# First layer of a two-layer network: the order of h, y and mid on TensorE, tile by tile or two tiles at a time

### What does this kernel compute?

```python
# layer 0, conditioning: h, then y
W = W_sess[session_ids]; b = b_sess[session_ids]
h = gelu(einsum('bct,bch->bht', x * cmask, W) + b[:, :, None], approximate=False)
y = (einsum('bht,hs->bst', h, W2) + b2[None, :, None]) * tmask[:, None, :]
# layer 0, experts: mid and the logits are what the kernel calls mid
logits = y_flat @ Wr.T
gates = softmax(two largest of logits, others -inf)
mid = einsum('tf,erf->ter', y_flat, A)
x1 = x + 4.0 * sum_e gates[:, e] * (mid[:, e] @ B[e].T)
# layer 1
z = x1 @ W.T + 2.0 * lora(x1)                         # eight experts, two used
out = x1 + z @ W_base.T + b_base + 0.5 * update(z)    # update: a linear map built from enc, coefs and masks
```

### What was edited?

The loop over tiles becomes a loop over pairs of tiles. Each pass does h of two tiles with any gather behind its own h, then y and mid of one tile and y and mid of the next. The places of product_kept, product_g and product_wb are set anew in the pass; all waits, the buffers, and the programs of the other engines are as they were.

```diff
--- before.py
+++ after.py
@@ -927,20 +927,25 @@
             for _ in range(KEEP_WARM):
                 mm(bank[0][:, 0:P], ident[:, :], ident[:, :], start=True, stop=True)
 
-            for t in range(NT):
-                layer_h(t)
-                if t in GATHER_AT:
-                    gather(GATHER_AT[t])
-                if t == 0:
+            for u in range(NT // 2):
+                first = 2 * u
+                for t in (first, first + 1):
+                    layer_h(t)
+                    if t in GATHER_AT:
+                        gather(GATHER_AT[t])
+                if u == 0:
                     product_kept()
-                if t >= 1:
-                    layer_y(t - 1)
-                if t == G_AT:
+                if first in WB_AT:
+                    product_wb(WB_AT[first])
+                for t in (first - 1, first):
+                    if t >= 0:
+                        layer_y(t)
+                    if t >= 1:
+                        layer_mid(t - 1)
+                if first <= G_AT <= first + 1:
                     product_g()
-                if t >= 2:
-                    layer_mid(t - 2)
-                if t in WB_AT:
-                    product_wb(WB_AT[t])
+                if first + 1 in WB_AT:
+                    product_wb(WB_AT[first + 1])
             layer_y(NT - 1)
             turn_gm(0)
             layer_mid(NT - 2)
```

### What does the profiler show before the change?

The page is one execution under the profiler, slowest core; times in us unless marked ns, Lnnn a source line. Parts: engine busy times, 40 slices in busy tenths (PEclk is TensorE's granted clock), DMA queues, the critical chain, the costliest instruction groups (busy, mean ns, idle before and its releaser), DMA issues.

```text
span 159.2 us, 3984 instructions
## 1 busy us (share of the span) xinstructions
PE 152.6 (96%) x1566; PEld 134.8 (85%) x1566; DVE 113.7 (71%) x315; ACT 68.3 (43%) x154; POOL 48.2 (30%) x50
## 2 busy tenths in 40 slices
PE   6999899999999799999999999999999999999992
PEld 6987687787787587888998999989999989999991
DVE  0698383789999983895756786768776687765663
ACT  0589754999798444333422203221142202211120
POOL 1350432111469492333333323314332033300000
PEclk9999999999999999999999999999999999999999
DMA  4973999982201600000250111711011110111105
GB/s 140 325 234 116 274 278 391 399 347 78 70 0 25 247 0 4 0 0 0 45 222 0 68 66 33 296 70 66 13 53 70 66 54 16 66 70 66 66 0 198
DMA packets 8369, 18.03 MB, mean 113 GB/s; under 512 B 1176, under 2 KB 1952, under 8 KB 7840
## 3 DMA queue, kind: packets, MB, share of 16 engines
q1 hardware_dynamic: 7616, 16.98, 31.0%
q10 hardware_dynamic: 736, 0.81, 1.5%
HBM read 13.58 MB, written 4.21 MB: 112 GB/s over the span
## 4 chain that ended last, share of the span: by engine, by line
PE 85%; DMA 3%; DVE 3%; POOL 2%; ACT 2%; SPq 1%; issue 1%; POOLq 0%; DVEq 0%; ACTq 0%
PE bank L997 36%; PE bank L967 8%; PE bank L882 7%; PE bank L825 6%; PE bank L840 6%; PE bank L916 5%; PE bank L853 4%; PE bank L921 4%; DMA mid<-kept_rows 2%; PE bank L892 2%; PE bank L787 2%; ACT hact L373 1%; PE bank L903 1%; PE bank L808 1%; DMA kept_rows<-kept 1%; POOL gm L283 1%
## 5 line engine op out<-in xcount | busy, mean ns | idle before, releaser
L456 ACT ACTIVATE g<-top 128x1 f32<-128x1 f32 x16 | 4.7, 295 | 55.7 <-DVE top L713 55.7
L373 ACT ACTIVATE hact<-bank,h_bias 128x512 f32<-128x512 f32 x32 | 20.3, 692 | 2.5 <-PE bank L825 2.3
L997 PE MATMUL bank<-mxh,x1h 128*128 128x392 f32 (+1 forms) x64 | 20.6, 322 | 0.0
L997 PE MATMUL bank<-mxh,wb_h 128*128 128x392 f32 (+1 forms) x64 | 20.6, 322 | 0.0
L840 PEld LDWEIGHTS bank<-small,hact 128*64 128x64 f32 x512 | 16.2, 138 | 4.6 <-issue 4.0
L997 PE MATMUL bank<-mxl,x1h 128*128 128x392 f32 (+1 forms) x64 | 19.9, 311 | 0.0
L997 PE MATMUL bank<-mxl,wb_h 128*128 128x392 f32 (+1 forms) x64 | 19.9, 311 | 0.0
L997 PE MATMUL bank<-mxh,wb_l 128*128 128x392 f32 (+1 forms) x64 | 19.9, 311 | 0.0
L997 PE MATMUL bank<-mxh,x1l 128*128 128x392 f32 (+1 forms) x64 | 19.9, 311 | 0.0
L290 POOL TENSOR_TENSOR wb_l<-w_nat,wb_h 128x512 fp32r<-128x512 f32 x8 | 10.2, 1281 | 29.2 <-ACT wb_h L390 29.2
L840 PE MATMUL bank<-small,hact 128*64 128x64 f32 x512 | 18.4, 225 | 0.0
(11 more groups left out here) (133 smaller groups left out, 339.0 us busy)
## 6 DMA issues: line engine op xcount, KB each, us to landing
xn<-in_x SPq DMA_DIRECT2D x15, 256.0 KB, 4.3
out<-wbase SPq DMA_DIRECT2D x15, 256.0 KB, 2.0
xt<-in_x_t SPq DMA_DIRECT2D x2, 1024.0 KB, 6.5
w_nat<-in_x_t SPq DMA_DIRECT2D x2, 1024.0 KB, 5.0
wbase<-in_W_base SPq DMA_DIRECT2D x4, 256.0 KB, 5.6
w_nat<-in_W SPq DMA_DIRECT2D x4, 256.0 KB, 6.2
mid<-kept_rows SPq DMA_DIRECT2D x4, 136.0 KB, 3.4
xt<-in_dft SPq DMA_DIRECT2D x1, 512.0 KB, 5.1
```

What stands on the lines that cost most here:

```text
L373: a.activation(hact[:, t % 3, j, :], bank_a[t % 2][j][:, :], ACT.Gelu, bias=h_bias[:, 2 * t + j:2 * t + j + 1]).then_inc(h_ready, 1)
L997: last = mm(slots[t % 3][h][:, 0:(NX0, NX1)[h]], lhs[grp % 2][:, k, n * P:(n + 1) * P], rhs[:, k, half_x[h]], start=(k == 0 and part == 0) ...
```

### How fast was the old version?

| | before |
|---|---|
| time, median of 3 runs | 161.87 us (161.39 to 162.75) |
| the profiled execution: its own time | 161.49 us |
| its span | 159.2 us |
| granted TensorE clock | 1.00, 9 in each of the 40 slices |
| busy: PE, PEld | 152.6 us (96%), 134.8 us (85%) |
| busy: VectorE, ScalarE, GpSimd | 113.7 us (71%), 68.3 us (43%), 48.2 us (30%) |
| 10 to 30 us: PE, VectorE, ScalarE busy | 19.29, 13.00, 14.65 us of 20.00 |
| 30 to 40 us: the same | 10.00, 8.76, 10.00 us of 10.00 |
| 40 to 58 us: the same | 16.84, 17.42, 13.11 us of 18.00 |
| 60 to 70 us: the same | 10.00, 6.48, 3.50 us of 10.00 |
| chain that ended last | PE 85%, DMA 3%, VectorE 3%, GpSimd 2%, ScalarE 2% |

### What did the forecast say?

A chain through several engines was taken to bound the first layer, and TensorE alone from about 60 us. Terms 1.1 + 0.4 + 1.5 - 1.0 = 2.0 us on 161.9 gave 163.9 us, range 161.9 to 165.8.

### Faster or slower?

New time over old: 1.0323, so slower.

The changed kernel takes 167.81 us (166.74 to 169.37), against 162.31 us for the kernel before in the same runs: ratio 1.0323, 95% interval 1.0239 to 1.0406, slower. The ratio leaves slow executions out (one of the changed kernel's four), so it can differ by a few tenths of a us from the medians. The profiled execution of the changed kernel took 167.78 us with a span of 165.4 us, 6.2 us more than the 159.2 us before. TensorE's busy time is nearly the same (152.2 us against 152.6 us), so most of the loss is time in which TensorE waited; products that take longer at a lower clock count as busy (the y at 33.07 us takes 1.93 us, with a granted clock of 0.79 from 32 to 34 us and 0.50 from 34 to 36 us, where y took 1.15 us before).

The account below looks back on a forecast made before the run.

Parts of the forecast that it names:

- product_kept late costs 1.1 us, by the load of mid and TensorE's wait for it: First layer: kept copied near 12.7, not 11.61, delaying its store, mid's load and save, and TensorE; 1.1 us on the path.
- product_g at the pair's end, 0.4 us more: Before the third gather: product_g, behind both y and mid, ends about 28.1; even, gelu and gather some 1.5 us later, 0.4 extra.
- VectorE has less room between 40 and 58 us, 1.5 us: Two y and mid in a row squeeze VectorE's add_wb, mask and save; product_wb waits for the add; 1.5 us until gm turns.
- 1.0 us gained: The sum's only gain, 1.0 us subtracted, for the four pairs in which h follows h with no gather between.
- The chances of 0.32 within 1% and 0.08 faster: Whole kernel's time: chance 0.32 of landing within 1%, 0.08 of being faster by over 1%; 0.60 went to slower.

### Why was the prediction wrong?

The prediction said 163.9 us, range 161.9 to 165.8, with 0.60 on slower by over 1%; measured 167.81 us, against 162.31 us before. The direction was right, the size was not. The main cause of the slowdown is that product_kept now stands behind h of the second tile: with that one product put back the changed kernel takes 164.03 us, 3.8 of the 5.5 us less. The step that failed is the price of this delay, put at 1.1 us.

- *product_kept late costs 1.1 us, by the load of mid and TensorE's wait for it.* This term failed: product_kept's place measured 3.8 us in the paired kernel (167.81 against 164.03 us) and 2.0 us when it alone was moved in the order tile by tile (164.39 against 162.40 us). Its first links held: the copy of kept was forecast near 12.7 us and came at 12.87; the save of mid came 0.94 us later. What was left out is the rest of SyncE's queue. SyncE's program waits for kept, stores it, waits for that, and only then issues the loads of W_base, tile 7 of x and W. Tile 7 was issued 1.5 us later (20.83 against 19.34) and taken up 2.9 us later (28.93 against 26.04). The trace of the kernel before, 9 to 34 us, shows ScalarE idle 2.98 us for this very load at 26.04, right ahead of `even`, its copy of product_g's result, at 26.58; the third gather, which needs what VectorE makes of `even`, follows without a wait:

```profile
...
19.34 0.51 SPq L185 DMA_DIRECT2D xn<-in_x  x1
...
26.04 0.63 ACT L336 ACTIVATE xh<-xn 128x512 fp32r<-128x512 f32 x1 [2.98 <-DMA xn<-in_x]
...
28.25 1.11 PE L787 MATMUL bank<-w_sess,select 128*128 128x128 f32 x8
...
```

As TensorE was busy all that time (8.00 of the 8.00 us from 24 to 32 us) I take it that this wait cost nothing, and the prediction did not ask what a later load would do. The prediction had the third gather come 1.5 us later; it came 3.0 us later (31.24 against 28.25), behind a wait of TensorE of 2.46 us. With tile 7's load alone put earlier, product_kept still late, the changed kernel took 165.93 us, 1.9 us less.

- *What that wait grew into.* The chain of waits of the changed kernel, 24 to 68 us (start, length, what; L787 is the gather, L825 h, L840 y, L853 mid), and the stretches around it (us: busy time and instructions of PE, PEld, VectorE, ScalarE, GpSimd, then granted clock, DMA share, GB/s):

```profile
...
20.83 8.08 DMA xn<-in_x
28.93 0.64 ACT xh L336
...
30.20 0.76 DVE wsum L646 x2
...
31.24 1.00 PE bank L787 x8
32.24 0.90 PE bank L825 x6
33.14 1.86 PE bank L840 x32
34.99 0.91 PE bank L853 x16
...
```

```profile
...
28.00:30.00 2.00, 0.78 (x6) 0.29 (x4) 0.41 (x1) 1.07 (x3) 0.00 (x0) 1.00 1.05 397
30.00:32.00 2.00, 0.76 (x8) 0.94 (x8) 2.00 (x6) 2.00 (x5) 0.00 (x0) 1.00 1.04 380
32.00:34.00 2.00, 2.00 (x27) 1.52 (x27) 0.34 (x1) 2.00 (x5) 0.00 (x0) 0.79 1.08 415
34.00:36.00 2.00, 2.00 (x42) 2.00 (x40) 0.75 (x2) 2.00 (x5) 0.00 (x0) 0.50 0.96 382
36.00:38.00 2.00, 2.00 (x51) 1.89 (x50) 1.96 (x5) 2.00 (x4) 0.00 (x0) 0.86 0.35 116
...
```

TensorE had 0.78 us of work from 28 to 30 us and 0.76 us from 30 to 32 us. The granted clock then fell: 0.79 in the mean of 32 to 34 us, 0.50 from 34 to 36 us, 0.86 in the next stretch and 1.00 from 38 to 40 us. y and mid on the chain took 1.86 and 0.91 us there, where they took 1.08 and 0.48 us before: 1.2 us lost in these two, which the sum had no term for. That it is a second price of the same wait is my reading: all slices before the gap stand at 9, and so do all slices of the kernel before.

- *product_g at the pair's end, 0.4 us more.* Its end was forecast at 28.1 us and was 27.87 us, but it set nothing in the changed kernel: `even` waited for tile 7. With tile 7 early it did: ScalarE waited 2.49 us for product_g. With pairs in tiles 0 to 7 alone, product_g at the pair's end and product_kept in its place, the kernel took 162.99 us beside 162.56 us, ratio 1.0031 (0.9996 to 1.0067). So the term, together with what the one pair of h side by side gains there, is at most about 1.1 us and may be none.
- *VectorE has less room between 40 and 58 us, 1.5 us.* The mechanism held, and the size nearly. With pairs in tiles 8 to 15 alone the kernel took 164.36 us beside 162.56 us, ratio 1.0094 (1.0057 to 1.0131), 1.5 us by the ratio. What its three pairs of h side by side gain, some 0.5 us at 0.18 us each, is in this, so the term itself is nearer 2 us. VectorE, which in the kernel before never waited for another engine from 39 to 58 us, there waits 2.5 us in three places for y, which now stands behind two h; it makes the add later, and TensorE then waits 3.2 us ahead of product_wb. In the paired kernel with product_kept in its old place, moving product_wb 1 and 3 behind the first mid of the pair shrank that wait from 3.2 to 1.0 us but gained nothing (164.41 against 164.03 us), as the wait ahead of mid grew from 0.8 to 2.2 us.
- *1.0 us gained.* No run shows this last term of the sum. It was the author's estimate of what the four pairs gain in which h follows h with no gather between them. In its place the runs showed less: two h side by side take 1.60 us on the chain of the kernel with pairs in the second half, where two single ones took 0.89 us each: 0.18 us for a pair, 0.7 us for four. In the second half, where three of the four pairs lie, TensorE's waits for VectorE are larger (3.2 us ahead of product_wb alone). Where the 0.18 us come from is not shown. In the kernel before, the weight load stands idle 0.36 to 0.38 us between an h, with weights of 64 rows, and the y behind it, with 128; in the kernel with pairs in the second half it stands idle 0.04 us ahead of a second h (48.23). But the change of rows is not shown to be the cause: in the kernel before it also stands idle 0.33 us between product_g and the mid at 24.26, both with 128 rows, and under 0.1 us on the way back, from mid to the next h (its load for mid ends at 24.82, the one for h begins at 24.89).
- *The chances of 0.32 within 1% and 0.08 faster* would have needed VectorE to have its work ready in the paired order too, and the late start to be absorbed at the DMA. Neither happened: VectorE waited 1.6 us for y from 39 to 58 us of the changed kernel, and the delay was 1.5 us at the issue of tile 7 and 2.9 us at its arrival. Counted from the first h, tile 7 was taken up after 16.6 to 17.3 us in five profiled executions with product_kept in its old place, and after 19.7 and 19.8 us in two with it late; the loads stood in their old order in all seven.

The two causes don't add up exactly: product_kept late in the old order costs 2.0 us (164.39 us, ratio 1.0129), the pairs with product_kept in its place 1.6 us (164.03 us, ratio 1.0119), both together 5.5 us. That some of the 1.9 us between is the fall of the clock is likely: each of the four executions of the changed kernel has a mean granted clock of 0.98 or 0.99, where most of the others have 1.00. In the four kernels measured beside one another that had executions of both kinds, those with 0.99 took on average 1.1 to 1.4 us longer than those of the same kernel with 1.00, so my estimate is that the changed kernel loses at least that much by the clock. No run isolates it. Nor was it tried why tile 7 took 8.1 us in the DMA queues where it had taken 6.7 us.

### What carries over to other kernels?

When a product is moved, follow each reader of its result into that engine's whole program. Here the store of kept was issued 1.3 us later (13.12 against 11.86), and the load of tile 7, which has nothing to do with kept but stands behind it in SyncE's program, 1.5 us later. Note also what stands in order behind a wait of an engine off the critical path: with ScalarE's 2.98 us for that load the third gather followed without a wait; with the load taken up 2.9 us later, TensorE waited 2.46 us ahead of it. And VectorE was 97% busy from 40 to 58 us in the kernel before. With two tiles' work issued in a row on TensorE it waited 2.5 us for y (pairs in the second half, 39 to 58 us) and TensorE then 3.2 us for its add, even though the work of both was unchanged; the small gain for a pair of h side by side (0.18 us) has to be set against that.

### What did the runs show of the hardware?

- The granted clock fell after some waits of TensorE and not after others. In profiled executions it fell to 0.50 in a stretch of 2 us after waits of 2.46 us (changed kernel, 31.24) and 2.37 us (pairs in the second half, 51.70), but also after waits of 1.40 us (product_kept late in the order tile by tile, 30.62) and 1.48 us (product_kept back and product_wb moved, 29.34). The kernel with tile 7 loaded earlier kept a clock of 1.00 through a wait of 2.36 us, with TensorE busy 1.21, 1.28 and 0.36 us in three successive stretches of 2 us from 46 us on; pairs in the second half had 1.20, 1.32 and 0.30 us in the same stretches, and there the clock fell. So neither the length of one wait nor the busy time ahead of it alone decides. In the kernel before, whose longest wait between 8 and 66 us was 1.2 us, the clock stood at full all along in the profiled execution; two of the 19 executions that were measured beside the kernels with pairs in one half alone have a mean of 0.99.
- One load arrived later by more than it was issued late: tile 7, issued 1.5 us later in the changed kernel, was taken up 2.9 us later. From issue to use it took 6.7 to 7.4 us in the five profiled executions with product_kept in its old place and the loads in their old order, and 7.5 and 8.1 us in the two with product_kept late and the loads in their old order. The DMA share from 24 to 32 us was between 1.03 and 1.06 in all of them; that the full queues are the reason is not shown.
